# Twelve-sublayer perceiver on one core: fewer meetings of the engines, later weight loads, two PSUM banks for maxima and values, and GpSimd beside VectorE in one attention

**Profiler page.** One profiled execution on the slowest core, in us unless ns is written; L12 is line 12 of the kernel. 1 busy time (PEld: TensorE's weight loads), 2 busy tenths in 40 slices (PEclk: granted clock), 3 DMA queues, 4 the chain that ended last, 5 costly groups with the idle time before them and its releaser, 6 DMA issues. The chain is left out here.

```text
span 3848.4 us, 36893 instructions
## 1 busy us (share of the span) xinstructions
PE 3043.1 (79%) x10814; PEld 1539.6 (40%) x10814; DVE 2425.6 (63%) x3834; ACT 1675.8 (44%) x3333; POOL 1085.5 (28%) x940
## 2 busy tenths in 40 slices
PE   6799999998498979999802368888835689998696
PEld 2344444444265634444501223333324334444363
DVE  7588888885065527777295547777753357775145
ACT  3355555553142226666201146666611146664241
POOL 0013333335000005666200006565610035665000
PEclk9899999999698989999855579999966899999898
DMA  1200000000600020110001010000000111100301
GB/s 39 87 1 18 18 18 18 18 10 1 172 1 1 1 90 27 35 35 10 11 6 51 18 34 9 18 10 1 1 30 11 39 71 35 35 27 1 101 1 39
DMA packets 73351, 110.38 MB, mean 29 GB/s; under 512 B 15776, under 2 KB 61760, under 8 KB 71744
## 3 DMA queue, kind: packets, MB, share of 16 engines
q1 hardware_dynamic: 73152, 108.03, 8.7%
HBM read 106.96 MB, written 1.05 MB: 28 GB/s over the span
## 5 line engine op out<-in xcount | busy, mean ns | idle before, releaser
L695 POOL TENSOR_TENSOR acc<-acc,probs 128x512 f32<-128x512 f32 (+2 forms) x768 | 981.3, 1278 | 803.0 <-ACT probs L514 779.5
L395 PE MATMUL psum<-QT,ctxT 128*128 128x512 f32 (+1 forms) x1248 | 638.9, 598 | 30.8 <-DMA ctxT<-in_ctx_T 28.2
L412 PE MATMUL psum<-probs,ctx_rows 128*128 128x512 f32 (+1 forms) x1248 | 638.9, 598 | 17.1 <-ACT QT L507 6.4
L595 DVE TENSOR_TENSOR probs<-probs,psum 128x512 f32<-128x512 f32 (+2 forms) x832 | 558.6, 676 | 40.8 <-PE psum L436 40.8
L533 ACT COPY probs<-psum 128x512 f32<-128x512 f32 (+2 forms) x624 | 363.8, 583 | 299.5 <-PE psum L395 296.0
L349 PE MATMUL psum<-wk_sb,ctxT 128*128 128x512 f32 (+1 forms) x832 | 391.8, 599 | 29.0 <-DMA ctxT<-in_ctx_T 17.3
L618 DVE SCALAR_TENSOR_TENSOR top<-psum,hidden,top 128x512 f32<-128x512 f32 (+1 forms) x384 | 287.6, 749 | 157.2 <-ACT probs L533 154.9
L692 POOL COPY acc<-probs 128x512 f32<-128x512 f32 x64 | 45.4, 709 | 1165.2 <-ACT probs L514 1165.2
L412 PEld LDWEIGHTS psum<-probs,ctx_rows 128*128 128x128 f32 (+1 forms) x1248 | 233.0, 191 | 325.7 <-issue 274.2
L468 ACT ACTIVATE ksq<-psum 128x1024 f32<-128x1024 f32 (+1 forms) x208 | 212.5, 1022 | 304.5 <-PE psum L349 301.3
L514 ACT ACTIVATE probs<-probs,hidden 128x512 f32<-128x512 f32 (+1 forms) x416 | 299.3, 724 | 59.0 <-DVE probs L595 58.8
(11 more groups left out here) (410 smaller groups left out, 4006.9 us busy)
## 6 DMA issues: line engine op xcount, KB each, us to landing
ctx_rows<-in_ctx_rows SPq DMA_DIRECT2D x24, 832.0 KB, 4.4
ctxT<-in_ctx_T SPq DMA_DIRECT2D x24, 800.5 KB, 5.2
ctxT<-in_ctx_T SPq DMA_DIRECT2D x8, 792.5 KB, 4.3
wq_sb<-in_L_xattn_Wq SPq DMA_DIRECT2D x3, 2048.0 KB, 7.8
wo_sb<-in_L_xattn_Wo SPq DMA_DIRECT2D x3, 2048.0 KB, 9.7
wd<-in_L_ffn_wd SPq DMA_DIRECT2D x1, 3072.0 KB, 11.9
w_q<-in_L_attn_w_aq SPq DMA_DIRECT2D x8, 256.0 KB, 3.5
w_o<-in_L_attn_w_ao SPq DMA_DIRECT2D x1, 2048.0 KB, 10.5
```

The costliest lines, as they stand in the source:

```text
L395: nc.tensor.matmul(M.bank[i % BANKS][0:m, :], key, M.QT[:, s, HG * (g % U):HG * (g % U + 1), :], start=True, stop=True).then_inc(S["scored ...
L412: last = nc.tensor.matmul(M.bank[V_BANK], rows[0:m, s % 2, t, :], probs[0:m, j % RING, :], start=t == 0, stop=t == NT - 1)
L595: nc.vector.tensor_tensor(x, x, M.bank[M_BANK][0:m, :], ALU.subtract).then_inc(S["shifted"], 1)
L695: nc.gpsimd.tensor_tensor(a, a, x, ALU.add).then_inc(S["summed"], 1)
```

**Old kernel.**

| what | value |
|---|---|
| median of 3 runs | 3847.69 us (3847.55 to 3851.03) |
| the profiled execution | 3850.31 us |
| its span, first to last instruction | 3848.4 us |
| TensorE matmul / weight load busy | 79% / 40% of the span |
| VectorE / ScalarE / GpSimd busy | 63% / 44% / 28% |
| granted TensorE clock, mean | 0.894 |
| moved by DMA | 110.38 MB |

**Task.**

```
q, k, v = split(layernorm(x) @ w_qkv.T)         # each 16 heads of 16 per token
att = softmax(q @ k.T / sqrt(16))               # 16 x 16 per token
y   = (att @ v) -> heads first, then flattened -> @ w_proj.T ; x = x + y
```

**Modification.**

- Behind a stage's block SP still clears the semaphores, but the second meeting is gone. The cleared semaphores are given out again only after a later block's end. The same for `fetch`, `wide_attention` and `ffn_L0`.
- The masked cross attentions use two PSUM banks in turn for the values (3 and 7) and two for the maxima (5 and 6); the waits go back two groups. The other kinds keep one.
- `wide_attention` issues group 0, its tables and biases ahead of the layernorm; group 1, the output weights, groups 2 and 3 and then the expert weights are issued by SP inside the attention's block. TensorE waits for the output weights ahead of the first join.
- `attention_L1`: ScalarE writes the values turned (`vT`, feature by head) so that VectorE and GpSimd read them in order. GpSimd makes the products of tiles 1 and 3, VectorE those of tiles 0 and 2 and all sums.

```
 def stage(nc, *names):
...
         with nc.Block() as block:
             yield block, sems
+        release_cleared()
         for s in sems.values():
             nc.sync.sem_clear(s)
-        nc.all_engine_barrier()
+        release_later(ctx)
...
 def fetch(nc, *pairs):
...
         nc.sync.sem_clear(arrived)
-        nc.all_engine_barrier()
+        release_later(ctx)
```

```
+def release_later(ctx):
+    HELD.append((BLOCKS[0], ctx.pop_all()))
+
+def release_cleared():
+    BLOCKS[0] += 1
+    while HELD and HELD[0][0] < BLOCKS[0]:
+        HELD.pop(0)[1].close()
```

```
-    V_BANK, T_BANK, M_BANK, X_BANK = 3, 4, 5, 6
+    V_BANKS, M_BANKS = ((3, 7), (5, 6)) if kind == "mask" else ((3,), (5,))
+    T_BANK, X_BANK = 4, 6
...
-                        if t == 0 and g >= 1:
-                            pe.wait_ge(S["value_kept"], g)
+                        if t == 0 and g >= len(V_BANKS):
+                            pe.wait_ge(S["value_kept"], g + 1 - len(V_BANKS))
...
-                        if g >= 1:
-                            pe.wait_ge(S["shifted"], NT * g)
+                        if g >= len(M_BANKS):
+                            pe.wait_ge(S["shifted"], NT * (g + 1 - len(M_BANKS)))
```

```
-        for g in range(GROUPS):
-            for k in range(KD):
...
-                load(g, wo[:, :, :], wo_src)
-        if then:
-            then()
+        load_group(0)
+        if rotary:
+            load(0, rot[:, :], A["c_rot128"])
+            load(0, cs[:, :, :], A["c_cs128"])
...
+        load(0, table[:, 1, :], A[replace])
...
         layernorm(nc, M)
...
+            @block.sync
+            def _(sp):
+                load_group(1)
+                sp.dma_start(wo[:, :, :], wo_src).then_inc(S["wo_in"], 16)
+                for g in range(2, GROUPS):
+                    load_group(g)
+                if then:
+                    then()
+                sp.wait_ge(S["wo_in"], 16)
...
                 def join(u):
                     g, t = divmod(u, 4)
                     pe.wait_ge(S["o_copied"], u + 1)
+                    if u == 0:
+                        pe.wait_ge(S["wo_in"], 16)
...
-        nc.all_engine_barrier()
+        release_later(semaphores)
```

```
+        def turn_values(t):
+            return lambda bank, step: nc.scalar.copy(vT[:, t, :, :].rearrange("p d j -> p j d"),
+                                                     bank.rearrange("p (j d) -> p j d", d=D))
...
+            BY_POOL, BY_DVE = (1, 3), (0, 2)
...
+            def weights_and_values(t):
+                return (att[:, t, :, :].unsqueeze(2).broadcast_to([P, H, D, H]),
+                        vT[:, t, :, :].unsqueeze(1).broadcast_to([P, H, D, H]))
...
+            @block.gpsimd
+            def _(pool):
+                for n, t in enumerate(BY_POOL):
+                    nc.gpsimd.tensor_tensor(pooled[:, n, :, :, :], *queries_and_keys(t), ALU.mult).then_inc(S["pool_qk"], 1)
+                pool.wait_ge(S["normal"], 1)
+                for n, t in enumerate(BY_POOL):
+                    pool.wait_ge(S["qk_summed"], n + 1)
+                    nc.gpsimd.tensor_tensor(pooled[:, n, :, :, :], *weights_and_values(t), ALU.mult).then_inc(S["pool_av"], 1)
...
-                for t in range(TILES):
-                    step(nc.vector.tensor_tensor(prod[:, :, :, :], part(t, 0).unsqueeze(2).broadcast_to([P, H, H, D]),
-                                                 part(t, 1).unsqueeze(1).broadcast_to([P, H, H, D]), ALU.mult))
+                for t in BY_DVE:
+                    step(nc.vector.tensor_tensor(prod[:, :, :, :], *queries_and_keys(t), ALU.mult))
                     step(nc.vector.tensor_reduce(att[:, t, :, :], prod[:, :, :, :], AX.X, ALU.add))
+                for n, t in enumerate(BY_POOL):
+                    dve.wait_ge(S["pool_qk"], n + 1)
+                    nc.vector.tensor_reduce(att[:, t, :, :], pooled[:, n, :, :, :], AX.X, ALU.add).then_inc(S["qk_summed"], 1)
...
+                for n, t in enumerate(BY_DVE):
+                    step(nc.vector.tensor_tensor(prod[:, :, :, :], *weights_and_values(t), ALU.mult))
+                    nc.vector.tensor_reduce(O[:, t, :, :], prod[:, :, :, :], AX.X, ALU.add).then_inc(S["o_ready"], 1)
+                    dve.wait_ge(S["o_ready"], n + 1)
+                for n, t in enumerate(BY_POOL):
+                    dve.wait_ge(S["pool_av"], n + 1)
+                    nc.vector.tensor_reduce(O[:, t, :, :], pooled[:, n, :, :, :], AX.X, ALU.add).then_inc(S["o_ready"], 1)
...
-                for t in range(TILES):
-                    sp.wait_ge(S["o_ready"], t + 1)
+                for n, t in enumerate(BY_DVE + BY_POOL):
+                    sp.wait_ge(S["o_ready"], n + 1)
```

More of the change, by code:

```diff
@@ L411, in _ @@
                         else:
-                            last = nc.tensor.matmul(M.bank[V_BANK], rows[0:m, s % 2, t, :], probs[0:m, j % RING, :],
+                            last = nc.tensor.matmul(M.bank[V_BANKS[g % len(V_BANKS)]], rows[0:m, s % 2, t, :], probs[0:m, j % RING, :],
                                                     start=t == 0, stop=t == NT - 1)
@@ L1099, in wide_attention, with load_group @@
             qk_bias, v_bias, o_bias = sb("qk_bias", [P, 2, HEADS]), sb("v_bias", [P, HEADS * HD]), sb("o_bias", [P, DIM])
-        arrived = [ctx.enter_context(nc.semaphore(unique(f"group_in{g}"))) for g in range(GROUPS)]
-        ready = [0] * GROUPS
+        semaphores = ctx.enter_context(ExitStack())
+        arrived = [semaphores.enter_context(nc.semaphore(unique(f"group_in{g}"))) for g in range(GROUPS)]
+        ready = [0] + [16 * 3 * KD] * (GROUPS - 1)
         def load(g, dst, src):
             nc.sync.dma_start(dst, src).then_inc(arrived[g], 16)
-            ready[g] += 16
-        for g in range(GROUPS):
+            if g == 0:
+                ready[g] += 16
+        def load_group(g):
             for k in range(KD):
@@ L1111, in wide_attention @@
                          src[n * g:n * g + n, k * P:(k + 1) * P, :].rearrange("h p e -> p h e"))
[L1112 to L1123, removed]
-                load(g, wo[:, :, :], wo_src)
-        if then:
-            then()
+        load_group(0)
+        if rotary:
+            load(0, rot[:, :], A["c_rot128"])
+            load(0, cs[:, :, :], A["c_cs128"])
+        if rows:
+            load(0, qk_bias[:, 0, :], rows["Q"])
+            load(0, qk_bias[:, 1, :], rows["K"])
+            load(0, v_bias[:, :], rows["V"].broadcast_to([P, HEADS * HD]))
+            load(0, o_bias[:, :], rows["O"].broadcast_to([P, DIM]))
+        load(0, table[:, 1, :], A[replace])
+        if not rotary:
+            load(0, table[:, 0, :], A["c_keep"])
         layernorm(nc, M)
@@ L1818, with __init__ @@
     E, F = 32, 96
-    def __init__(self, nc, A, ctx):
+    def __init__(self, nc, A, ctx, semaphores):
         E, F = self.E, self.F
@@ L2000, in ffn_L0 @@
         W.clear()
-        nc.all_engine_barrier()
 def attention_and_experts_L0(nc, M, A):
-    with ExitStack() as ctx:
-        W = ExpertWeights(nc, A, ctx)
+    with ExitStack() as ctx, ExitStack() as semaphores:
+        W = ExpertWeights(nc, A, ctx, semaphores)
         attention_L0(nc, M, A, W.issue)
         ffn_L0(nc, M, A, W)
+        release_later(semaphores)
 ROUND = 1.5 * 2.0 ** 23
```

47 lines of the change are left out of this document (23 added, 24 removed).

**Estimate beforehand.** No engine bounds the whole; stages follow each other, so prices add: 52 + 11 + 70 + 5 = 138 us off 3850.31 gives 3712.3, and the median 2.6 us lower gives 3710. Range 3682 to 3729, the forecast's own 3702 to 3718.

**Effect.** Run time went down by 3.7%.

The changed kernel takes **3705.05 us** (median of 4 runs, 3702.52 to 3705.80) where the kernel before takes 3847.62 (4 runs): 0.9627 of its time, 95% interval 0.961 to 0.9644, 142.6 us less. The forecast was 3710, 137.7 less; 3705 lies in its own range of 3702 to 3718. The profiled execution took 3704.4 us with a span of 3702.6, 145.8 less than the span of before, at a granted clock of 0.911 (0.894 before). Lines of the code have moved: L41 is now L56, L395 L412, L412 L429, L436 L453, L595 L612, L640 L657, L1104 L1122, L1161 L1188.

The account below looks back on a forecast made before the run.

Parts of the forecast that it names:

- Second meetings: At stage ends: 103 meetings at 0.3 us (31 us) plus clears no longer waited for; 52 us saved.
- the clears come back: At stage ends: engines run ahead, then wait on SP behind its clears; meetings give 31, total 3731 us; chance 0.07.
- Two banks: Masked cross attentions: the spread of maxima no longer waits for the last subtraction; 11 us saved, values' bank 1 of it.
- The upper end of 13: Masked cross attentions: the most that the second banks were given, 13 us, against an expected 11.
- Loads: Wide attentions of L0 and L3: start no longer held by later loads; 49 and 21 us, 70 us together.
- L1's attention: Products shared with GpSimd, turned values: queries by keys lose 7 us, weights by values win 12; net 5 us saved.
- The forecast's own course: L1's attention: products in one line, GpSimd first in queries by keys, VectorE first after the softmax; 0.42 for the whole forecast.
- by eight 10.2 us: L1's attention: a GpSimd product of 4096 elements, taken as eight times a 128x512 sum of 1.28 us.
- keep the port between its two products: L1's attention rival: VectorE waits through both GpSimd products; 8 us lost instead of 5 won, 3723 us; chance 0.22.
- VectorE first in both: L1's attention rival: VectorE begins first in both phases, 33.6 us each; 14 us won, 3701 us; chance 0.15.
- No exclusion: L1's attention rival: GpSimd's products hide beside VectorE's, phases of 26.6 us; 28 us won, 3687 us; chance 0.12.
- Slower: L1's attention rival: GpSimd products with broadcast operands cost 45 us each, making the kernel slower than before; chance 0.02.

Follow-up runs that it names:

- e1: Changed kernel with its 103 second meetings put back behind the semaphore clears, as before; 3753.62 us.
- e4: Changed kernel with one PSUM bank each for maxima and values in the masked cross attentions again; 3713.84 us.
- e9: Changed kernel with two banks for the maxima but one for the values in the masked cross attentions; 3703.65 us.
- e10: Changed kernel with two banks for the values but one for the maxima in the masked cross attentions; 3714.45 us.
- e3: Changed kernel with all loads of the two wide attentions issued ahead of the layernorm again; 3763.64 us.
- e6: Changed kernel with a small GpSimd memset ahead of its first product in queries by keys, so VectorE begins first; 3694.55 us.
- e7: Changed kernel with one operand of each of VectorE's four products in L1's attention kept in PSUM, filled by ScalarE; 3689.23 us.
- e11: Changed kernel with one operand of each of VectorE's four L1 attention products in PSUM, a repeat run beside the changed kernel; 3685.23 us.

**Why the prediction was right.**

The sign and the size held. Of the two large terms the loads came within 1 us and the meetings within 2 by the times (5 by the spans); the two small ones were low by 3 and 7. By its steps:

- **Second meetings: 52 taken, 50 to 52 shown** by the times of e1, 47 to 48 by its span. The split was off both ways: a meeting is 0.33 us and not 0.30, 34 to 38 us in all and not 31, and the clears were worth 9 to 14 us and not 21. The rival "the clears come back" was half true, and the meeting's own cost made up for it: that the sum came out is in part luck.
- **Two banks: 11 taken, 14.1 shown** by e4, e9 and e10. The hold of 0.33 us was right; left out was that the product behind a held one comes 0.07 to 0.08 us later too, and the values' bank, put at 1 us, gave 3.1. The upper end of 13 was too low. VectorE, which could have held TensorE next, did not.
- **Loads: 70 taken, 69.2 in the trace** (48.6 + 20.6), of which e3 brings 63.4 back in those stages, with a shorter issue. The starts were put at 9 and 12 us after the layernorm began and came at 8.5 and 12.9. No later load is waited for.
- **L1's attention: 5 taken, 12.1 shown.** The forecast's own course came to the letter: GpSimd first out of the meeting, VectorE first after the softmax, one product at a time, sums beside them, turned products at 4.42 us. The order out of the meeting was taken from a gap of 0.10 us; it came by 0.02 us, and by as much in all ten profiled executions that start this way, so it was right with less to spare than thought. The turned copies, put at 0, take 0.59 us for 0.37, and only the last stands ahead of the phases. What failed is one size, "by eight 10.2 us" from the 128x512 row: a GpSimd product of 4096 elements takes 8.74 us alone. Four products by 1.46 us are 5.8 of the 7.1 us missed. The estimate of 9.0 us from the figure of the Trainium skill (GPSIMD Engine Reference, 3.1 Elementwise — side-by-side cycle accounting) for 2048 elements was nearer than the row times eight.
- **Rivals.** GpSimd did not keep the port between its two products: in both phases VectorE's product went between them. VectorE first in both is e6: it did not come by itself, and gives 8.5 us where the rival had 9. No exclusion is refuted by the 13.00 us. Slower lay far off.

Why eight times the row is too much for the GpSimd product is not shown. The page of before has a shorter product with a broadcast operand as well, and it costs 0.62 us for 256 elements, half of the 1.28 of the earlier trace rows for 512:

```profile
L680 POOL TENSOR_TENSOR kn<-kn,rk 128x256 f32<-128x256 f32 (+1 forms) x104 | 62.5, 622 | 480.5 <-DVE rk L579 480.5
```

That is 2.4 and 2.5 ns an element at the two short sizes and 2.13 at the long one.

The terms shown make 51 + 14 + 69 + 12 = 146, or 142 with the meetings by the spans (47), against 142.6 by the medians and 145.8 in the spans.

**What to carry to other kernels.**

When two engines are to share a load, look at what both of their instructions read before dividing the work: here half of the products on GpSimd gave 1.6 us while both engines read two SBUF operands, and 18 once VectorE took one of its operands from PSUM. A duration scaled up by eight from a short instruction was 17% too long here (10.2 us for 8.74), and a second short size would have said the same, so such a term needs a wide range. And between stages price the whole stretch that an engine spends on what others wait for (issuing loads, clearing semaphores): 48.6 of the 51.3 us that TensorE stood idle ahead of L0's attention went with loads that were not needed yet.

**What was not expected of the hardware.**

TensorE's granted clock moves the time of stages that no edit touches. e7 and e11 are the same kernel, with spans of 3690.9 and 3684.1 us. The small stage ahead of L2's local attention (L980 to L1005) and that attention, by the view of windows, of e7 and of e11:

```profile
2781.80:2790.10 8.30, 1.94 (x8) 1.53 (x8) 3.26 (x8) 1.01 (x1) 0.00 (x0) 0.50 0.01 1
2790.10:2814.50 24.40, 22.16 (x138) 21.90 (x138) 5.53 (x8) 5.21 (x12) 0.00 (x0) 0.71 0.06 23
```

```profile
2779.40:2787.50 8.10, 1.92 (x8) 1.52 (x8) 3.24 (x8) 1.01 (x1) 0.00 (x0) 0.50 0.01 1
2787.50:2808.40 20.90, 19.42 (x138) 19.16 (x138) 5.54 (x9) 5.18 (x12) 0.00 (x0) 0.76 0.08 27
```

Ahead of the attention TensorE was busy 1.9 of 8 us, and its clock at the lower level, 0.50; inside it rises to the upper one, sooner in e11, and the same 138 matmuls take 19.4 us and not 22.2. Here that is 3.5 us; the stage behind the first (91.7 against 89.3) and L2's context stage (580.7 against 578.4) give 2.4 and 2.3 more. There TensorE's busy time differs too for the same matmuls (64.4 against 61.7 us and 479.8 against 476.2), at mean clocks of 0.96 against 0.97 and of 0.92 in both; that the clock is the cause in these two as well is likely and not shown. So a span of this kernel is known to some 7 us, and a stage's own length tells what the whole can't. What sets the moment of the rise was not tried.

Two GpSimd instructions back to back, the second with nothing to wait for, let a waiting VectorE instruction in between (the second product is recorded with 12.9 us, 4.2 of them behind VectorE's). And who of the two begins first is a matter of 0.01 to 0.06 us.
